# Two hardware loops over groups and images written out as straight code

**Profile.** How to read it: one execution, slowest core, us unless ns; L and a number is a source line. 1 busy time by engine, 2 the same in 40 slices (tenths; PEclk the granted TensorE clock), 3 DMA queues, 4 the chain that set the end, 5 groups by cost and what they waited for, 6 DMA issues and landing times.

```text
span 6509.8 us, 195581 instructions
## 1 busy us (share of the span) xinstructions
PE 6143.2 (94%) x73264; PEld 4954.7 (76%) x73264; DVE 3870.6 (59%) x6330; ACT 4043.6 (62%) x5970; POOL 3728.4 (57%) x4567
## 2 busy tenths in 40 slices
PE   6999999999699999999999999999999999999998
PEld 6999999999577777767776776777677767767776
DVE  2222222222377777766777776777677767777775
ACT  3343443444377777766776776777677767767776
POOL 2222222222377777766776776777677767767776
PEclk9999999999799999999999999999999989999999
DMA  4434443443255555545554554555455545555553
GB/s 113 106 100 108 114 105 100 105 110 87 68 119 118 120 118 119 118 107 113 119 119 110 119 119 108 118 119 119 107 118 119 119 106 118 119 115 118 118 118 83
DMA packets 1053189, 724.55 MB, mean 111 GB/s; under 512 B 431124, under 2 KB 1024116, under 8 KB 1052116
## 3 DMA queue, kind: packets, MB, share of 16 engines
q1 hardware_dynamic: 1023028, 672.74, 45.6%
q0 software_dynamic: 29184, 38.71, 2.5%
HBM read 401.80 MB, written 309.23 MB: 109 GB/s over the span
## 4 chain that ended last, share of the span: by engine, by line
PE 64%; DVE 5%; issue 4%; ACT 1%; DVEq 0%; POOL 0%; SPq 0%; DMA 0%; ACTq 0%; POOLq 0%
PE ps_pv L1080 13%; PE ps_ring L1021 9%; PE ps_t L1065 9%; PE ps_ring L1144 7%; PE ps_s L1052 6%; PE ps_ring L1135 3%; PE ps_xc L1121 3%; PE ps_ring L1030 3%; PE ps_ring L1106 3%; DVE b_sq_hi L926 2%; PE ps_ring L1038 2%; DVE b_o L946 2%; PE ps_ring L1032 1%; PE ps_ring L1031 1%; PE ps_ring L1039 1%
## 5 line engine op out<-in xcount | busy, mean ns | idle before, releaser
L1080 PEld LDWEIGHTS ps_pv<-b_vd,b_probs_t 128*64 128x64 f32 x24576 | 807.4, 139 | 332.8 <-issue 332.8
L910 DVE TENSOR_REDUCE b_mx<-ps_s 128x12 f32<-128x588 f32 x1024 | 789.4, 771 | 375.2 <-PE ps_s L1052 369.1
L223 POOL TENSOR_SCALAR xn<-xin,aff 96x896 f32<-96x896 f32 x192 | 234.5, 1221 | 1218.0 <-DVE aff L330 1205.3
L803 ACT ACTIVATE b_probs_t<-ps_t 128x588 f32<-128x588 f32 x1024 | 689.3, 673 | 375.7 <-PE ps_t L1065 375.7
L1080 PE MATMUL ps_pv<-b_vd,b_probs_t 128*64 128x18 f32 x24576 | 909.4, 214 | 0.0
L1065 PE MATMUL ps_t<-b_const,b_probs 128*128 128x128 f32 x6144 | 883.1, 280 | 0.6 <-ACT b_probs L812 0.3
L706 POOL TENSOR_TENSOR b_mid_lo<-b_mid,b_mid_hi 128x392 fp32r<-128x392 f32 x768 | 793.1, 1033 | 116.3 <-POOL b_mid_hi L702 3.5
L417 PE MATMUL ps_conv<-toep_hi,blocks_hi 128*128 128x304 f32 (+5 forms) x4032 | 844.8, 291 | 0.0
L417 PE MATMUL ps_conv<-toep_hi,blocks_lo 128*128 128x304 f32 (+5 forms) x4032 | 839.4, 290 | 0.0
L417 PE MATMUL ps_conv<-toep_lo,blocks_hi 128*128 128x304 f32 (+5 forms) x4032 | 838.4, 290 | 0.0
L1065 PEld LDWEIGHTS ps_t<-b_const,b_probs 128*128 128x128 f32 x6144 | 706.6, 142 | 125.5 <-issue 92.7
(11 more groups left out here) (141 smaller groups left out, 12455.2 us busy)
## 6 DMA issues: line engine op xcount, KB each, us to landing
stacked_qk<-b_planes SPq DMA_DIRECT2D x3072, 73.5 KB
b_q_st<-stacked_qk SPq DMA_DIRECT2D x256, 441.0 KB, 4.6
b_k_st<-stacked_qk SPq DMA_DIRECT2D x512, 220.5 KB, 5.3
toep<-filters_padded SPq DMA_DIRECT2D x96, 936.5 KB, 7.1
b_xs<-x_scratch SPq DMA_DIRECT2D x224, 147.0 KB, 5.5
out<-b_outs SPq DMA_DIRECT2D x224, 147.0 KB, 5.5
xin<-x SPq DMA_DIRECT2D x96, 336.0 KB
x_scratch<-x1t POOLq DMA_DIRECT2D x96, 336.0 KB, 5.6
```

The lines of the kernel that those rows point to most:

```text
L803: act.activation(pt[:, p % 2, :, :, 0:TOK], ps_t[:, :, :].rearrange("k a (b w t) -> k (a b) w t", b=4, w=2)[:, 0:HEADS // 2, :, 0:TOK], AC ...
L910: dve.tensor_reduce(mx[:, p % 2, :].rearrange("q (g j) -> q g j", g=2), scores, AX.X, ALU.max).then_inc(S["mx_done"], 1)
L1080: ins = pe.matmul(ps_pv[WS * w:WS * w + WS, col:col + 2 * VA], pt[:, p % 2, h, w, :], vd[:, par, 2 * p + w, h, :, :].rearrange("k a d -> k ...
```

**Starting point.**

| what | value |
|---|---|
| runs | 6512.82 us median, 6506.76 to 6529.54 |
| profiled execution | 6511.52 us, its span 6509.8 us |
| instructions | 195581 |
| granted TensorE clock, mean | 0.98 |
| PE busy | 6143.2 us (94%) |
| PE weight load busy | 4954.7 us (76%) |
| DVE busy | 3870.6 us (59%) |
| ACT busy | 4043.6 us (62%) |
| POOL busy | 3728.4 us (57%) |
| chain that ended last | PE 64%, DVE 5%, issue 4% |
| instruction DMA queues | 10.19 MB and 2.91 MB |

**Computes.**

```
x: (32, 96, 56, 56) float32
x = x + conv(gn(x))        # depthwise, 31x31 taps, 96 channels, padding 15, plus bias
x = x + vit(gn(x))         # shifted 7x7 windows, shift 3: per window of 49 tokens x 96 channels
                           #   t = t + attention(ln(t)) @ wo + bo      (12 heads of 8)
                           #   t = t + gelu(ln(t) @ w1 + b1) @ w2 + b2 (hidden 384)
gn: group norm in 32 groups of 3 channels, no scale or shift
```

**Patch.** Both `steps` functions call `step` for every index in Python, so that each engine's stream has no loop, and every count waited for and every address is a constant. What `step` emits is otherwise the same.

```diff
 # conv_pass: B = 4, NIT = 8
         def steps(eng, step):
-            for s in range(B):
-                step(0, s)
-            with eng.Fori(1, NIT, 1) as i:
+            for i in range(NIT):
                 for s in range(B):
                     step(i, s)
             for s in range(2):
...
 # window_pass: B = 8, BATCH = 32
-    AHEAD = 4
...
         def steps(eng, step):
-            for i in range(AHEAD):
+            for i in range(BATCH):
                 for s in range(B):
                     step(i, s)
-            with eng.Fori(1, BATCH // AHEAD, 1) as k:
-                for u in range(AHEAD):
-                    for s in range(B):
-                        step(AHEAD * k + u, s)
             for s in range(MLPS):
                 step(BATCH, s)
```

**Outcome.** Change in run time: -1.8%.

The kernel with both loops written out takes 6389.84 us (median of four runs, 6389.54 to 6406.73) against 6509.79 us before (four runs, 6483.2 to 6529.54). The ratio is 0.9824, 95% interval 0.9801 to 0.9846: 120 us less. The profiled execution after took 6406.73 us (span 6404.9 us, granted clock 0.987) and is the longest of its four; the other three lie within 0.6 us of each other at clocks of 0.990 and 0.991.

What follows compares the result with a forecast made beforehand. The prediction took the kernel to be bound by TensorE's own stream where the change acts. Window turns 95, conv part 9 and pace 20 us made 124 us off 6512.8: 6389 us, range 6365 to 6430.

Steps and rivals of the forecast that it cites:

- the price of one pass: Window part's loop: a turn costs 596.7 - 580.9 = 15.8 us; six turns between seven passes, 95 us.
- My strongest way to the other side: Fetching 8 times as much distinct code leaves turn-sized gaps several times every four images, about 6600 us; slower: chance 0.03.
- The step that was wrong: Where the change acts, TensorE's own stops move the end directly; the waits of DVE, ACT and POOL do not.
- The pace: Window part: straight strips take 18.05 us against 18.15 in the loop; 22 us over 224 strips, 20 counted.
- The conv part: x1t results come 16.6 to 16.7 us apart, 18.2 across a turn: 1.5 us, six times, 9 us.
- The sum: Whole kernel: 95 + 9 + 20 = 124 us off 6512.8.

**Why the prediction was right, and where it leaned on a wrong reason.**

**The main cause.** The kernel was held by TensorE's stream (PE is busy 94% of the span), and at each of the six turns of the window part's loop that stream stopped and then ran on at a lower clock. In the window part the six stretches that hold these turns lost 93 us of about 120: 84 us at the turns, and 9 us in a further drop of the clock away from any turn. With one turn in place of six the kernel took 6448.5 us against 6508.9, and with fourteen, each of them cheaper, it took 6582.5; in the kernel with no turns (6389.8 us), the granted clock is 1.00 from 2000 to 6300 us and every strip takes 18.05 us.

**What a turn costs.** I took the price of one pass, 15.8 us, six times. The six are not alike: 25.8, 8.1, 15.9, 16.1, 18.9 and 8.6 us. Their mean of 15.6 us agrees partly by chance, since the first holds a drop of the clock of 9 us that is no turn's; the turns alone cost 14.0 us on average. The windows of the kernel before show what differs:

```profile
3434.00:3470.00 36.00, 28.43 (x368) 21.16 (x367) 20.90 (x37) 20.79 (x33) 20.59 (x27) 0.91 0.35 81
4021.00:4057.00 36.00, 29.65 (x263) 21.35 (x257) 15.37 (x27) 14.05 (x23) 12.82 (x16) 0.62 0.31 71
5215.00:5251.00 36.00, 29.90 (x239) 21.70 (x238) 14.31 (x25) 13.68 (x23) 12.85 (x16) 0.57 0.31 71
```

The idle time is nearly the same at all three, 6 us. Over 36 us the granted clock is 0.91, 0.62 and 0.57, and the prices are 8.1, 15.9 and 18.9 us. Between the first two the time at 1.2 GHz grows by 2 x (0.91 - 0.62) x 36 = 21 us and the price by 7.8 us. That is 0.37 us lost for each microsecond at 1.2 GHz. In the kernel with TensorE alone straight, 0.91, 0.76 and 0.59 went with 4.8, 9.3 and 15.0 us, which gives 0.44, although TensorE's own idle time was down to some 2 us. With passes of two images, where a turn has one idle time of 3.4 to 3.9 us, 0.95 and 0.57 went with 5.2 and 15.8 us, 0.39. So a turn of the kernel before is about 6 us of idle time and, by an estimate from these pairs, some 0.4 us on top for each microsecond at the lower clock, 2 to 13 us in all. Not the length of the stop but the clock behind it made most of the difference between turns.

**Why the stream stops.** The idle time is "issue": no semaphore and no operand ends it. The DMA view of the seven microseconds around a turn, 4023.5 to 4030.5 (queue, kind: packets, MB, share of 16 engines):

```profile
q8 instruction: 2, 0.03, 2.1%
q14 instruction: 4, 0.03, 1.7%
```

The Trainium skill, "Runtime: NRT & Kernel Launch", section "Instruction fetch mechanics", says that prefetch is purely sequential and that a taken branch to code outside the two pages held forces a fetch before the engine goes on. The traces agree: instruction packets come in a cluster at the turn, TensorE idles 3.60 and 2.51 us, and both are gone in straight code. Here packets of two queues stand at the turn. With the other four engines written out and TensorE alone looped, only two packets of q8 are left there, one in each of the two idle times of 3.36 and 3.06 us, and q8 is the queue whose bytes fall when TensorE is written out (10.19 to 9.63 MB): by this TensorE waited for its own code. The loop moved 13.1 MB of code and the straight kernel 11.9 MB, so the body of 32 strips was not kept from pass to pass. My strongest way to the other side was gaps from fetching eight times as much distinct code (it is four times: 32 images against four ahead of the loop and four in it). It rested on the body being kept, and no such gap came.

**The step that was wrong.** I said that a turn matters on TensorE alone and that the waits of VectorE, ScalarE and GpSimd do not move the end. With TensorE alone written out the kernel took 6452.5 us, half of the gain; with the other four alone written out, 6508.4 us, none of it. VectorE's turn idles it for 2.36 us, TensorE waits 2.04 us for its result, and the clock falls all the same, to 0.76 over the 36 us behind. The turns of the engines lie side by side and the longest hides the rest, so either half of the change is worth 56 and 0 us, and both together 119. The forecast came out in spite of this step, since the change removes all of the turns at once; for a change of TensorE's stream alone the same reasoning would have missed, and did: 6385 to 6405 us expected, 6452.5 measured.

**The pace.** I put 20 us on the computed counts, with an "if". It measured 0.10 us for each of 224 strips, 23 us. A strip stays at 18.15 us in passes of 14 images, and with short passes it sets in at the loop's entry, 290 us before the first turn. TensorE's own register work makes most of it: with TensorE alone looped a strip takes 18.12 us, with the others alone looped 18.08, with none 18.05. That the register instructions themselves are the cost is argued and not shown: computed counts and addresses are what the loop adds to a strip away from the turns, and no run changed them alone.

**The conv part.** I expected 9 us from six turns at 1.5 us. It became 11.1 us, and it is TensorE's own: with TensorE alone straight the window part begins at 1683.19 us and in the straight kernel at 1683.36, with the others alone straight at 1695.40, before at 1694.42. The two kernels that changed only the window part's passes have it at 1692.61 and 1697.93, so the 11 us are good to some 3 us either way. A turn there costs 18.18 - 16.79 = 1.4 us against the same step of the straight kernel, six of them 8 us; the rest lies within that spread.

**The sum.** 93 + 23 + 11 = 127 us against 120 measured and 124 forecast, where I had 95, 20 and 9; the 93 include the 9 us that belong to no turn. The same terms come near two other kernels. Over the 6389.8 us of the straight kernel, TensorE alone straight keeps 59 us of turns and 0.03 x 224 = 7 us of pace: 6456, measured 6452.5. Two long passes keep one turn (16), the pace (23) and the conv part's 11: 6440, measured 6448.5; the 8 us between stay unexplained, as far as they are not the start, which differs from trace to trace. The price per turn did not carry over to shorter passes: fourteen turns cost 11.1 us each and not 15.5.

**What to carry to other kernels.**

What a turn of a hardware loop cost here is what it did to the busiest engine: price it from the distance between equal marks over several turns and the granted clock behind each, not from the idle time (6 us here) and not from one turn (8 to 19 us here). Engines that turn together hide each other's turns, so take the loop off all of them or expect a part of the gain at best. With a body of 32 strips, writing the loop out moved no more code than looping. Where a loop must stay, fewer and longer passes bring a good part of the gain: one turn in place of six gave 60 of 120 us.

**What the runs showed that was not expected.**

- A stop of TensorE of 2.04 us was followed by a granted clock of 0.76 over 36 us, and one of 6 us in two parts by anything from 0.57 to 0.91. In the kernel before, at 2959.3 us and away from any turn, TensorE waited 1.01 us for a result of ScalarE, and the clock over the 38 us from 2955 was 0.73. The size of the stop does not tell how long the lower clock lasts.
- With passes half as long, the turn of the window part had one idle time of about 3.6 us in place of 3.6 + 2.5, and cost 5 to 16 us. The second packet of q8 is still there (at 2259.0 to 2259.5, with the stop from 2255.34 to 2259.03), but TensorE no longer stops for it; why is open.
- The start of the window part took 98.9 us up to the first strip's mark in the trace of before, 120.0 us in that of the straight kernel, and 104.8 to 107.6 us in the four others, by when the clock came back. So two executions can differ by up to some 20 us there; whether it is also what set the one run of 6406.73 us apart from the three at 6389.5 to 6390.1 us was not seen, since only that one has a trace.
